# A three-layer Perceiver block on one core: every stage a function, six pairs in flight, latent attention in 64x64 quarters

**Trace summary.** How to read it: one execution, slowest core, us unless ns; L and a number is a source line. 1 busy time by engine, 2 the same in 40 slices (tenths; PEclk the granted TensorE clock), 3 DMA queues, 4 the chain that set the end, 5 groups by cost and what they waited for, 6 DMA issues and landing times.

```text
span 540.9 us, 10041 instructions
## 1 busy us (share of the span) xinstructions
PE 499.6 (92%) x3733; PEld 305.3 (56%) x3764; DVE 346.9 (64%) x816; ACT 221.4 (41%) x505; POOL 85.9 (16%) x123
## 2 busy tenths in 40 slices
PE   5889799999999999999999999999999999999754
PEld 3465356656465666656465665656465665656332
DVE  1236767585766767586766767586666758575464
ACT  1237134453433445353443445353444445344131
POOL 1023221101112120112112120111212110110200
PEclk9999799999999999999999999999999999999686
DMA  8999966848486775838477684848577583830000
GB/s 283 359 378 385 312 221 208 290 119 312 129 288 234 243 284 165 310 122 293 164 253 273 230 279 146 305 125 289 205 243 284 188 308 121 299 128 11 0 11 10
DMA packets 62608, 119.09 MB, mean 220 GB/s; under 512 B 13792, under 2 KB 24544, under 8 KB 62176
## 3 DMA queue, kind: packets, MB, share of 16 engines
q1 hardware_dynamic: 62560, 118.45, 63.2%
HBM read 116.33 MB, written 2.10 MB: 219 GB/s over the span
## 4 chain that ended last, share of the span: by engine, by line
PE 53%; issue 25%; SPq 7%; DVE 7%; POOL 4%; DMA 3%; ACT 0%; POOLq 0%; DVEq 0%
PE S L340 15%; PE T L425 5%; PE O L378 5%; PE T L297 3%; POOL rstd L1144 3%; SPq L213 3%; PE M L308 3%; PE O L445 3%; PE T L363 3%; PE T L435 3%; PE M L507 3%; DMA last_sb<-in_ctx_last 3%; DVE xn L650 2%; PE S L471 2%; PE T L401 2%
## 5 line engine op out<-in xcount | busy, mean ns | idle before, releaser
L340 PE MATMUL S<-ctx_t_sb,qk_t 128*64 128x512 f32 (+1 forms) x512 | 97.5, 513 | 0.7 <-ACT qk_t L952 0.7
L378 PE MATMUL O<-rows_sb,prob_t 128*64 128x256 f32 x768 | 93.5, 385 | 0.1
L378 PEld LDWEIGHTS O<-rows_sb,prob_t 128*64 128x64 f32 x768 | 51.1, 136 | 28.0 <-issue 5.5
L340 PEld LDWEIGHTS S<-ctx_t_sb,qk_t 128*64 128x64 f32 x512 | 31.8, 138 | 54.3 <-issue 52.3
L1144 POOL TENSOR_TENSOR rstd<-var_eps,minus_half 128x1 f32<-128x1 f32 x48 | 26.4, 550 | 164.6 <-DVE var_eps L645 164.6
L1165 POOL TENSOR_TENSOR k_heads<-k_t,consts_sb 128x512 f32<-128x512 f32 x32 | 32.7, 1043 | 62.7 <-ACT k_t L1020 62.7
L1152 POOL TENSOR_SCALAR last_part<-last_sb,prob,rsum 128x256 f32<-128x256 f32 x16 | 8.9, 557 | 196.4 <-DVE rsum L683 171.0
L425 PE MATMUL T<-k_heads,q_t 128*64 128x512 f32 x128 | 35.4, 632 | 3.8 <-issue 3.8
L717 DVE TENSOR_TENSOR k_heads<-O,consts_sb 128x512 f32<-128x512 f32 x32 | 20.6, 686 | 21.5 <-PE O L412 21.5
L363 PE MATMUL T<-consts_sb,prob 128*128 128x128 f32 x208 | 32.4, 282 | 2.1 <-ACT prob L976 2.1
L1034 ACT ACTIVATE hidden<-hidden,qh 128x1024 f32<-128x1024 f32 x15 | 17.2, 1149 | 40.6 <-DVE qh L802 40.6
(11 more groups left out here) (149 smaller groups left out, 917.6 us busy)
## 6 DMA issues: line engine op xcount, KB each, us to landing
ctx_t_sb<-in_ctx_t SPq DMA_DIRECT2D x96, 512.0 KB, 6.7
rows_sb<-in_ctx_rows SPq DMA_DIRECT2D x96, 512.0 KB, 6.4
ctx_t_sb<-in_ctx_t SPq DMA_DIRECT2D x32, 65.0 KB, 6.2
x_ln<-in_x SPq DMA_DIRECT2D x16, 128.0 KB, 6.5
mixed_sb<-in_ctx_tail SPq DMA_DIRECT2D x32, 64.0 KB, 7.7
last_sb<-in_ctx_last SPq DMA_DIRECT2D x32, 64.0 KB, 7.0
x_res<-in_x SPq DMA_DIRECT2D x16, 128.0 KB, 7.1
out<-y_sb SPq DMA_DIRECT2D x16, 128.0 KB, 6.4
```

Of the source, the lines that this page charges most:

```text
L340: mm = pe.matmul(S[half(b), at:at + hi - lo], q_t[:, d, half(b)], ctx_t_sb[b][:, d, lo:hi], start=(d == 0), stop=(d == DC - 1))
L378: mm = pe.matmul(O[half(b), 0:D], prob_t[:, c, half(b)], rows, start=(c == 0), stop=(c == FULL), skip_group_check=True)
```

**Old kernel.**

| what | before |
|---|---|
| median of 3 runs | 543.79 us (543.24 to 543.92) |
| the profiled execution's own time | 542.69 us |
| its span | 540.9 us |
| PE busy | 499.6 us, 92%, 3733 instructions |
| PE weight loads (overlapping) | 305.3 us, 56% |
| DVE busy | 346.9 us, 64% |
| ACT busy | 221.4 us, 41% |
| POOL busy | 85.9 us, 16% |
| DMA | 119.09 MB, mean 220 GB/s |
| mean granted TensorE clock | 0.971 of full speed |

**Task.**

```python
# cross attention: 64 queries against 1601 context rows and 64 new rows, one head of width 256
q, k_new, v_new = xn @ wq.T, xn @ wk.T, xn @ wv.T          # xn = layernorm(x)
attn = softmax(q @ concat(ctx, k_new).T / 16)
x = x + (attn @ concat(ctx, v_new)) @ wo.T
# latent attention: 16 heads of width 16, causal, keys and values through a latent of width 64
q = xn @ W_q.T; c = xn @ W_dkv.T; k = c @ W_uk.T; v = c @ W_uv.T
x = x + (causal_softmax(q @ k.T / 4) @ v) @ W_o.T + b
# MLP, ternary weights and activations rounded to 8 bits, inner width 1024
x = x + qlinear(silu(qlinear(xn, w_gate)) * qlinear(xn, w_up), w_down)
```

**Patch.** Every stage becomes a function of the pair, and each engine calls them in one list per step, from step 0 to the last. TensorE's list groups the stages by the form of their matmuls, and a pair passes through it in seven steps. The 128x128 forms stand together, then the quarter forms, then the score and value matmuls. The latent keys, values, scores and outputs are computed in tiles of 64 rows by 64 columns, four side by side. The transposed context and two thirds of the rows have two sets of buffers. The eight banks of PSUM are handed from stage to stage. The maximum and the exponential of the cross attention are each one instruction over all 1,665 keys. The copies of the transposed probabilities, divided before between ACT and DVE, all go to ACT. The down weight is loaded after gate and up are quantised, into the same buffer. The weights of the latent attention are permuted or doubled on the way in.

```diff
-        ctx_t_sb = [sb(f"ctx_t_sb{b}", [P, DC, KV]) for b in range(2)]
-        rows_sb = [sb(f"rows_sb{b}", [P, FULL, D]) for b in range(2)]
+        ctx_t_sb = [[sb(f"ctx_t_sb{h}{b}", [P, DC, KV]) for b in range(2)] for h in range(2)]
+        rows_sb = [[sb(f"rows_sb{h}{b}", [P, 8, D]) for b in range(2)] for h in range(2)]
+        rows_end_sb = [sb(f"rows_end_sb{b}", [P, 4, D]) for b in range(2)]
...
-        S = ctx.enter_context(nc.psum_tensor("S", [P, 4 * BANK], F32))
-        T = [ctx.enter_context(nc.psum_tensor(f"T{n}", [P, BANK], F32)) for n in range(2)]
-        O = ctx.enter_context(nc.psum_tensor("O", [P, BANK], F32))
-        M = ctx.enter_context(nc.psum_tensor("M", [P, BANK], F32))
+        PS = ctx.enter_context(nc.psum_tensor("PS", [P, 8 * BANK], F32))
...
-            def latent_scores(i, e):
-                after(pe, "k2_t_made" if e else "q2_made", i + 1)
-                pe.matmul(T[e][:], ident16[:], hidden16[:], start=True, stop=False, skip_group_check=True)
-                after(pe, "k_heads_hi" if e else "k_heads_lo", i + 1)
+            def latent_scores(p):
+                pe.wait_ge(s["q2_made"], due(p))
+                pe.wait_ge(s["k_heads_lo"], due(p))
+                pe.wait_ge(s["k_heads_hi"], due(p))
...
                 for b in range(2):
-                    mm = pe.matmul(T[e][half(b), :], q2_t[:, e, half(b)], k_heads[:, e, b, :, :],
-                                   start=False, stop=True, skip_group_check=True)
+                    for r in range(2):
+                        pe.matmul(banks[r][half(b), :], ident16[half(r), half(r)], hidden16[half(r), :, :],
+                                  start=True, stop=False, skip_group_check=True)
+                for e in range(DC):
+                    for b in range(2):
+                        for r in range(2):
+                            mm = pe.matmul(banks[r][half(b), e * GH * HALF:(e + 1) * GH * HALF],
+                                           q2_t[half(r), e, half(b)], k_heads[half(r), e, b, :, :],
+                                           start=False, stop=(e == DC - 1), skip_group_check=True)
...
-            def latent_values(j):
+            def latent_values(p):
...
                 for h in range(HP):
                     for b in range(2):
-                        mm = pe.matmul(O[half(b), h * HPW:(h + 1) * HPW], prob2_t[:, h, half(b)],
-                                       v_heads[:, b, h, :, :], start=True, stop=True)
+                        for t in range(2):
+                            mm = pe.matmul(pv_banks(t)[half(b), h * HPW:(h + 1) * HPW], prob2_t[half(t), h, half(b)],
+                                           v_heads[p % 2][half(t), b, h, :], start=True, stop=True, skip_group_check=True)
...
+            def step(t):
+                turn_o1(t - 3)
...
+                turn_prob3(t - 2)
+                turn_prob2(t - 2)
+                gate_1(t - 5)
+                cross_out(t - 3)
+                new_values(t - 1)
+                turn_prob1(t - 2)
+                turn_prob0(t - 2)
+                gate_0(t - 5)
+                up_1(t - 5)
+                turn_hq(t - 6)
+                turn_prob2_0(t - 4)
+                turn_xn2(t - 3)
+                queries(t - 1)
+                up_0(t - 5)
+                latents(t - 3)
+                latent_values(t - 4)
+                latent_keys_values(t - 3)
+                keys(t - 1)
+                down(t - 6)
+                turn_o2(t - 4)
+                latent_queries(t - 3)
...
+                latent_out(t - 4)
+                latent_scores(t - 3)
+                scores0(t - 1)
+                values1(t - 2)
+                scores3(t - 1)
+                scores1(t - 1)
+                scores2(t - 1)
+                values2(t - 2)
+                values3(t - 2)
+                values0(t - 2)
+                turn_xq(t - 4)
+                turn_prob2_1(t - 3)
+                turn_xn1(t)
+
+            for t in range(0, pairs + 6):
+                step(t)
...
-                dve.tensor_reduce(max_part[:, 0:1], S[:, 0:SPLIT], AX.X, ALU.max).then_inc(s["max_lo_made"], 1)
...
+            def cross_max(p):
+                dve.wait_ge(s["scores_mm2"], due(p))
+                dve.tensor_reduce(max1[:], PS[:, 0:KEYS], AX.X, ALU.max).then_inc(s["max_made"], 1)
...
+            def cross_exp(p):
+                act.wait_ge(s["minus_max_made"], due(p))
...
+                act.activation(prob[:], PS[:, 0:KEYS], ACT.Exp, bias=minus_max[:], scale=1.0 / D ** 0.5,
+                               accum_out=sum1[:]).then_inc(s["exp_done"], 1)
```

More of the change, by code:

```diff
@@ L53 @@
 NH = HEADS // DC
+GH = NH // 2
 HP = HEADS // 2
-HPW = 2 * (HD + 1)
+HPW = HD + 1
 def perceiver_kernel(nc, x, ctx_t, ctx_rows, ctx_tail, ctx_last, consts, wq, wk, wv, wo,
@@ new lines, in due, with due_half, each_pair, run @@
+        def due(p, each=1):
+            return each * (min(p, pairs - 1) + 1)
+        def due_half(p, each):
+            return each * (p // 2 + 1)
+        def each_pair(stage):
+            def run(p):
+                if 0 <= p < pairs:
+                    stage(p)
+            return run
+        def spread(eng, dst, src):
+            return eng.tensor_tensor(dst, src.rearrange("p (b k) -> p b k", b=2).unsqueeze(2).to_broadcast([P, 2, GH, HALF]),
+                                     head_rows.unsqueeze(1).unsqueeze(3).to_broadcast([P, 2, GH, HALF]), ALU.mult)
@@ new lines, in load_gate_up, with load_down, load_ctx0 @@
+            @each_pair
+            def load_gate_up(p):
+                for n, src in enumerate((w_gate, w_up)):
+                    sp.dma_start(w_raw[:, n, :], src).then_inc(s["gate_up_in"], 16)
+            @each_pair
+            def load_down(p):
+                if p == 0:
+                    sp.wait_ge(s["wquant01_made"], 2)
+                sp.dma_start(w_raw[:, 0, :], w_down).then_inc(s["down_in"], 16)
+            @each_pair
+            def load_ctx0(p):
+                load_ctx_part(p, 0)
@@ new lines, in load_ctx1, with load_ctx2, load_ctx3, load_rows0 @@
+            @each_pair
+            def load_ctx1(p):
+                load_ctx_part(p, 1)
+            @each_pair
+            def load_ctx2(p):
+                load_ctx_part(p, 2)
+            @each_pair
+            def load_ctx3(p):
+                load_ctx_part(p, 3)
+            @each_pair
+            def load_rows0(p):
+                load_rows_part(p, 0)
+            @each_pair
+            def load_rows1(p):
+                load_rows_part(p, 1)
+            @each_pair
+            def load_rows2(p):
+                if p >= 1:
+                    sp.wait_ge(s["values_mm2"], due(p - 1))
+                load_rows_part(p, 2)
@@ L278, in _, with load_x_res, store @@
-            run(sp, step)
-            sp.wait_ge(s["y_out"], 16 * pairs)
+                                 ctx_last[2 * p + b].partition_broadcast(HALF)).then_inc(s["last_in"], 16)
+            @each_pair
+            def load_x_res(p):
+                if p >= 1:
+                    sp.wait_ge(s["x1_made"], due(p - 1))
+                sp.dma_start(x_res[:], x_pair[p]).then_inc(s["x_res_in"], 16)
+            @each_pair
+            def store(p):
+                sp.wait_ge(s["y_made"], due(p))
+                sp.dma_start(out_pair[p], y_sb[p % 2][:]).then_inc(s[f"y_out{p % 2}"], 16)
@@ new lines, in _ @@
+            load_x_ln(0)
+            load_consts(0)
+            load_wqk(0)
+            load_ctx0(0)
+            load_wv(0)
+            load_ctx1(0)
+            load_ctx3(0)
+            load_ctx2(0)
+            load_x_ln(1)
+            load_rows0(0)
+            load_rows1(0)
+            load_rows2(0)
+            load_mixed(0)
+            load_last(0)
+            load_x_res(0)
+            load_ctx0(1)
+            load_ctx1(1)
+            load_weights(0)
+            load_ctx3(1)
@@ new lines, in _ @@
+            load_ctx2(1)
+            load_x_ln(2)
+            load_rows0(1)
+            load_rows1(1)
+            load_rows2(1)
+            load_mixed(1)
+            load_gate_up(0)
+            load_ctx0(2)
+            load_ctx1(2)
+            load_ctx3(2)
+            load_ctx2(2)
+            load_x_ln(3)
+            load_last(1)
+            load_x_res(1)
+            load_down(0)
+            load_rows0(2)
+            load_rows1(2)
+            load_rows2(2)
+            load_mixed(2)
@@ new lines, in _ @@
+            for p in range(3, pairs):
+                load_ctx0(p)
+                load_ctx1(p)
+                load_ctx3(p)
+                load_ctx2(p)
+                load_x_ln(p + 1)
+                load_last(p - 1)
+                load_x_res(p - 1)
+                store(p - 5)
+                load_rows0(p)
+                load_rows1(p)
+                load_rows2(p)
+                load_mixed(p)
+            load_last(pairs - 1)
+            load_x_res(pairs - 1)
+            store(pairs - 5)
@@ L282, in _ @@
+            store(pairs - 4)
```

(263 more changed lines are left out.)

1314 lines of the change are left out of this document (552 added, 762 removed).

**Forecast.** TensorE bounds the kernel: a trip of 30.77 - 1.1 - 0.6 + 0.4 - 0.4 - 1.2, about 27.9 us, saves 46 us over 16 pairs, from 543.8 to 497 us; a slightly better fill gives 494 us, range 470 to 517.

**Effect.** Run time went down by 10.8%.

The kernel takes 484.5 us after the change (483.8 to 484.9, 4 runs), beside 543.5 us before; the ratio is 0.892, with a 95% interval of 0.889 to 0.896. The profiled execution took 484.87 us.

What follows compares the result with a forecast made beforehand.

Steps and rivals of the forecast that it cites:

- TensorE bounds the loop: Steady loop: TensorE, busy 32.32 of 33 us, sets the time; only its instructions count if other engines hand over in time.
- The feared stall of 3 us or more a step: Cross attention: one maximum and one exponential over 1,665 keys stall TensorE, kernel about 560 us; chance of slower 0.09.
- Scores of the latent attention at half the price: Latent scores, 2.2 us a pair: four 64x64 tiles side by side take about half, -1.1 us a pair.
- Its keys, values and masks: Latent attention's keys, values and masks in quarters: perhaps -0.6 us more a pair, an estimate.
- The latent outputs: Latent attention, 1.1 us a pair: twice as many matmuls of half the size, 36 ns per instruction, so +0.4 us.
- The wait for normalized rows: TensorE's wait for normalized rows, 12.1 us in all: should mostly go, -0.4 us a pair.
- Grouping: TensorE's order: putting matmuls of one form together saves 1.2 us a pair, an estimate without a row of its own.
- The ends: Fill and drain: stay costly; deeper drain takes back most of the fill's gain, leaving 497 to 494 us.
- The double buffers: Double-buffered context: lets the DMA run ahead in the fill; no size of its own given.

**Why the prediction was right in direction and range, and which steps missed.**

The change made the kernel 59 us faster, 484.5 us against 543.5, because TensorE, which is busy without a gap in the steady loop, needs 26.47 us a pair instead of 30.77. Two causes carry this. Latent attention in 64x64 quarters is worth 1.81 us a pair: with that part alone put back into halves of the array the kernel took 511.7 us and its trip 28.28 us. The grouping of matmuls by form is worth about 2 us, an estimate from the price of an excursion, which is a run of half or quarter forms between two stretches of the 128x128 form. Four transposes moved as one block to between two groups of value matmuls made the trip 27.14 us, and spread one by one among them 28.04 us, which is 0.30 us for each of three more excursions with the same instructions. Removing two excursions from the old kernel alone shortened its trip by 0.35 us and the time by 6 us, after a new wait of 0.13 us. The old trip had ten excursions and the new one has two; one of the eight is inside the 1.81 us, and seven at 0.23 to 0.30 us make 1.6 to 2.1 us, an estimate. A wait of 0.27 us for normalized rows went too. Together that is 3.7 to 4.2 of the 4.30 us; the rest is not attributed. The shorter trip also needs the second set of context buffers, as the last point below shows.

The forecast was 494 us, 470 to 517, and went by TensorE's instructions. Step by step:

- That TensorE bounds the loop and the other engines hand over in time held: in the new steady loop it was busy 105.66 of 105.87 us. The feared stall of 3 us or more a step, by one maximum and one exponential over all keys, did not come. They take 1.89 and 1.65 us, and TensorE has the values to do meanwhile.
- Scores of the latent attention at half the price: forecast -1.1 us, measured from 1.92 us in halves to 0.97 us. Its keys, values and masks: forecast -0.6 us, measured about -0.9 us (masks 0.63 to 0.24, keys and values 1.08 to 0.57).
- The latent outputs were the wrong step. The forecast took 36 ns a matmul for a price per instruction and allowed +0.4 us for twice as many. Measured: 64 quarter instructions of 17 columns in 0.96 us, 15 ns each, beside 32 half instructions of 34 columns in 1.06 us, 33 ns each. So it is not a price per instruction. Within one tile that is 60 and 66 ns from one to the next, as if each tile paid by itself and four tiles side by side. Each instruction has a weight load of its own, and the 64 loads take about as long, so the profile does not tell whether the matmul or its load sets the price. The Trainium skill, in "TensorEngine Tiling (Array Packing)", section "Instruction Overhead", says that a matmul has an overhead of about 60 cycles, so that one of 1 column lasts as long as one of 60. The trace agrees that columns hardly count at this size (60 ns at 17, 66 ns at 34); an estimate from the page's figure, 60 cycles at 2.4 GHz, would be 25 ns, and the 60 ns a tile are more.
- The wait for normalized rows was put at 0.4 us a pair, about half of 12.1 us over 16 pairs (0.76 us each). But 5.0 us of it stood at the kernel's start and 2.9 us in its drain. In the loop it was 0.27 us, which went, and 9.2 us of such waits remain at the ends of the new kernel.
- Grouping was forecast at -1.2 us without a measured line behind it; the runs make it 1.6 to 2.1 us, the estimate above. The same page of the Trainium skill, section "Key Properties", says that a change of the tiling mode drains TensorE. The trace agrees that such a change costs time, 0.23 to 0.30 us there and back; no line of it shows the drain itself.
- The ends were mis-sized in the other direction. The forecast let the fill and the drain nearly cancel, to -3 us. By spans, 15 trips save 64.5 us, the fill gives 9.0 us more, and the drain takes 15.7 us back. The double buffers, which the forecast counted for the fill alone, also hold the loop: with loads kept back as for one set of buffers, the trip was 27.44 us and the kernel 507.8 us, since the context was issued behind the rows and landed late. The old kernel had one set of buffers, issued the context first, and its steady loop shows no wait of TensorE for context; whether that order would have served the new loop was not run.

The split into fill and drain is read from the end of the last scores, which is the start of the group behind them, the first line of each fence. In the kernel after:

```profile
411.61 1.68 PE L402 MATMUL PS<-rows_end_sb,prob_t 128*64 128x256 f32 x14
...
451.90 0.40 PE L613 MATMUL PS<-ident,xq 128*128 128x128 bf16 x2 [5.28 <-DVE xq L850]
...
466.40 0.40 PE L613 MATMUL PS<-ident,xq 128*128 128x128 bf16 x2 [4.31 <-DVE xq L850]
```

and in the kernel before:

```profile
485.08 0.66 PE L435 MATMUL T<-consts_sb,prob 128*128 128x128 f32 x4
```

The drain is 540.9 - 485.1 = 55.8 us before and 483.1 - 411.6 = 71.5 us after; what comes ahead of it, less 15 trips, is 485.1 - 461.6 = 23.5 us and 411.6 - 397.0 = 14.6 us. Of the 15.7 us by which the drain grew, 13.1 are TensorE's busy time (51.8 against 38.7 us) and 2.6 are idle time. So most of it is work of the pairs in flight, and the waits for VectorE's chain to `xq`, 5.28 and 4.31 us in the new drain, stand in place of others in the old (2.93, 2.82 and 4.72 us). Nor is the clock the reason: the mean granted clock was 0.85 in the new drain and 0.78 in the old. The same work is missing from the fill: ahead of the end of the last scores, beyond 15 trips, TensorE was busy about 15 us less than before, an estimate from 460.9 - 15 x 30.1 and 390.3 - 15 x 26.4 us. That is more than the 9.0 us that the fill gained. In the terms of the forecast, the trip came out 1.4 us shorter (23 us over 16 pairs), and the ends some 13 us dearer, as 16 x 4.30 = 68.8 us became 59.0 where 3 us more were expected. The two misses partly cancel, so that the time came out nearer to 494 us than either term was to its own.

**What to carry to other kernels.**

When TensorE is busy without a gap, read its timeline from start to start and count the excursions between tile forms: here each cost 0.23 to 0.30 us, and joining groups pays wherever the engines that feed them keep up. Moving a group also takes away the cover that it gave to a wait: one block of four transposes moved cost 0.29 us for the excursion and about 0.37 us for the wait behind it. A faster loop makes old slack into need: the old kernel did with one set of context buffers at 30.77 us a trip, and at 26.47 us the second set is worth 23 us of the kernel, with the loads in the order that it has. When more pairs are in flight, read fill and drain together: here the drain grew by 15.7 us, most of it work that the fill no longer had.

**What the runs showed of the hardware that was not expected.**

Small matmuls in quarters overlap almost fully: 15 ns from one instruction to the next at 17 columns, in four tiles, against 33 ns at 34 columns in two. Their weight loads overlap as well, 64 of them in about the same time:

```profile
291.67 1.02 PEld L594 LDWEIGHTS PS<-v_heads,prob_t 64*64 64x64 f32 x64
```

And a lone transpose among value matmuls is dear: it takes 0.26 us from its start to the next group's, and the four value instructions ahead of it 0.58 us instead of 0.43, beside 0.11 us for a transpose in a group.
